# New engine orders in a six-layer attention stage: inverse norms by log and exp, sums on GpSimd, and fewer, wider transfers of values

## The edit

- The inverse norms of q and k (128x16 numbers each) were `pow` on GpSimd, one per half, after a clamp there. Now VectorE clamps both halves in one instruction, ScalarE takes Ln and then Exp with scale -0.5, and VectorE makes one Newton step in three small instructions.
- The sums of the two halves of the rotation, `add_k` and `add_q` (128x1024 numbers each), move from VectorE to GpSimd.
- ScalarE's table sets are loaded by hand throughout the program, in place of a dummy activation or an automatic load. In the layers there are two loads a tile: the GELU set, and a set that has both Ln and Exp.
- The values are laid out by 8 transfers a tile, each of which writes 32 rows of v to the two blocks that read them, in place of 14 to 16. For this the two halves of a stack swap places in every second block: keys are read in swapped order there and the mask is swapped to match.
- All four lists are new.

```diff
-def scalar_bring(e, C, junk, function):
-
-    e.activation(junk[:], C["minus_half"], function)
+def scalar_load(e, functions):
+
+    e.preload_act_table_set(functions)
...
         self.qk = sbl("lay_qk", [P, 2 * INNER7])
         self.v = sbl("lay_v", [P, 2, INNER7])
-        self.blocks = sbl("lay_v_blocks", [P, WT, BLOCKS7, H7 // 2, DK7])
+        self.blocks = sbl("lay_v_blocks", [P, WT * BLOCKS7, H7 // 2, DK7])
...
     "tensor": (
-        "T0:-1 gate:-2 V0:-1 v1:0 T1:-1 v0:0 value:-2 V1:-1 mlp:-2 x:1 out:-1 rk0:1 shift:-1 kT0:0 qT0:0 rk1:1 S0:0 mlpT:-1 "
-        "kT1:0 rq1:1 qT1:0 rq0:1 S1:0"
+        "x:1 kT0:0 shift:-1 rk1:1 qT0:0 rk0:1 S0:0 qT1:0 kT1:0 rq1:1 mlpT:-1 rq0:1 S1:0 T0:0 gate:-1 v1:1 V0:0 value:-1 T1:0 "
+        "v0:1 V1:0 mlp:-1 out:0"
     ),
     "scalar": (
-        "O0:-1 C1:-1 O1:-1 v1:0 v0:0 x:1 bring:0 rk0:1 kT0:0 qT0:0 rk1:1 square_k:1 kT1:0 E0:0 qT1:0 rq1:1 mlpT:-1 rq0:1 square_q:1 "
-        "C0:0 E1:0 gate:-1"
+        "x:1 kT0:0 qT0:0 rk1:1 rk0:1 square_k:1 qT1:0 kT1:0 E0:0 mlpT:-1 rq0:1 rq1:1 square_q:1 C0:0 E1:0 gelus:-1 O0:0 "
+        "gate:-1 C1:0 exps:1 log:1 O1:0 seed:1 v1:1 v0:1"
     ),
     "vector": (
-        "M1:-1 squares_q:0 D1:-1 N1:-1 straight_q:0 add_q:0 value:-2 straight_k:0 mlp:-2 add_k:0 scale_k:0 out:-1 scale_q:0 "
-        "shift:-1 moments:-1 normalize:-1 M0:0 squares_k:1 D0:0 N0:0"
+        "straight_k:1 D0:0 N0:0 M1:0 squares_k:1 D1:0 N1:0 squares_q:1 value:-1 clamp:1 straight_q:1 newton:1 mlp:-1 scale_k:1 "
+        "out:0 scale_q:1 shift:0 moments:0 normalize:0 M0:1"
     ),
     "gpsimd": (
-        "clamp_q:0 root_q:0 bias:-1 table:2 eps:-1 rstd:-1 turned_k:1 clamp_k:1 turned_q:1 root_k:1"
+        "rstd:-1 table:1 turned_k:1 bias:-1 add_k:1 turned_q:1 add_q:1 eps:0"
     ),
 }
...
@@ -1681,21 +1688,17 @@
                     e.wait_ge(s["values_psum"], NU * (n - WT) + NU)
                 elif n == 0:
                     e.wait_ge(s["first_zeroed"], 1)
+                if n >= 2 and a < WT - 1:
+                    e.wait_ge(s["values_psum"], NU * (n - 2) + NU)
                 for r in range(2):
                     wait_read(e, ("v", r, n))
-                    v = lb.v[:, n % 2, 512 * r:512 * (r + 1)]
-                    own, before = slice(DK7 * r + WIN, DK7 * r + SPAN), slice(DK7 * r, DK7 * r + WIN)
                     for b in range(BLOCKS7):
-                        src = v[WIN * b:WIN * (b + 1)]
-                        e.dma_start(lb.blocks[own, a, b].rearrange("p h d -> p (h d)"), src).then_inc(s[f"laid{a}"], 16)
-                        if b < BLOCKS7 - 1:
-                            e.dma_start(lb.blocks[before, a, b + 1].rearrange("p h d -> p (h d)"), src).then_inc(s[f"laid{a}"], 16)
-                if a < WT - 1:
-                    if n >= 2:
-                        e.wait_ge(s["values_psum"], NU * (n - 2) + NU)
-                    for r in range(2):
-                        e.dma_start(lb.blocks[DK7 * r:DK7 * r + WIN, a + 1, 0].rearrange("p h d -> p (h d)"),
-                                    lb.v[P - WIN:, n % 2, 512 * r:512 * (r + 1)]).then_inc(s[f"laid{a}"], 16)
+                        o = DK7 * r + WIN * ((b + 1) % 2)
+                        k = BLOCKS7 * a + b
+                        readers = slice(k, min(k + 2, WT * BLOCKS7))
+                        src = lb.v[WIN * b:WIN * (b + 1), n % 2, 512 * r:512 * (r + 1)]
+                        e.dma_start(lb.blocks[o:o + WIN, readers].rearrange("p b h d -> p b (h d)"),
+                                    src.unsqueeze(1).to_broadcast([WIN, readers.stop - readers.start, 512])).then_inc(s[f"laid{a}"], 16)
             for t in range(WT):
...
-                            keys = at(n) * P + WIN * b
-                            mm = e.matmul(pair[WIN * b:WIN * (b + 1), odd, j * SPAN:(j + 1) * SPAN],
-                                          lb.qT[r, 4 * i + j, n % 2, WIN * b:WIN * (b + 1)], lb.kT[r, 4 * i + j, keys:keys + SPAN],
+                            keys = lb.kT[r, 4 * i + j, at(n) * P + WIN * b:at(n) * P + WIN * b + SPAN].rearrange("p (t k) -> p t k", t=2)
+                            mm = e.matmul(pair[WIN * b:WIN * (b + 1), odd, j * SPAN:(j + 1) * SPAN].rearrange("p (t k) -> p t k", t=2),
+                                          lb.qT[r, 4 * i + j, n % 2, WIN * b:WIN * (b + 1)], keys[:, ::-1] if b % 2 else keys,
                                           start=False, stop=True, skip_group_check=True)
                 mm.then_inc(s["scores_psum"], 1)
...
                     e.wait_ge(s[f"squares_ready_{what}"], n)
                 e.activation(lb.sq[:, part_of[what]], lb.raw[:, part_of[what]], ACT.Square).then_inc(s[f"sq_ready_{what}"], 1)
+            def log(n):
+                e.wait_ge(s["norms2_ready"], n + 1)
+                e.activation(lb.logs[:], lb.norm2[:, n % NORM_BUFFERS], ACT.Ln).then_inc(s["logs_ready"], 1)
+
+            def seed(n):
+                e.wait_ge(s["logs_ready"], n + 1)
+                if n >= 1:
+                    e.wait_ge(s["rnorms_ready"], n)
+                e.activation(lb.seeds[:], lb.logs[:], ACT.Exp, scale=-0.5).then_inc(s["seeds_ready"], 1)
+
             def gelu(n):
                 slot = ("gate", 0, n)
...
                 if what == "gate":
                     gelu(n)
-                elif what == "bring":
-                    scalar_bring(e, C, nb.junk, ACT.Exp)
+                elif what == "exps":
+                    scalar_load(e, "natural_log_exp_and_others")
+                elif what == "gelus":
+                    scalar_load(e, "gelu_and_others")
+                elif what == "log":
+                    log(n)
+                elif what == "seed":
+                    seed(n)
                 elif what.startswith("square"):
                     square(what[-1], n)
...
+            def newton(n):
+
+                r, k = lb.seeds[:], n % NORM_BUFFERS
+                e.wait_ge(s["seeds_ready"], n + 1)
+                e.scalar_tensor_tensor(lb.rest[:, 0], r, -0.5, r, ALU.mult, ALU.mult).then_inc(s["newton_step"], 1)
+                e.wait_ge(s["newton_step"], 2 * n + 1)
+                e.tensor_tensor(lb.rest[:, 1], lb.rest[:, 0], lb.norm2[:, k], ALU.mult).then_inc(s["newton_step"], 1)
+                e.wait_ge(s["newton_step"], 2 * n + 2)
+                e.scalar_tensor_tensor(lb.rn[:, k], lb.rest[:, 1], 1.5, r, ALU.add, ALU.mult).then_inc(s["rnorms_ready"], 1)
+
+            def clamp(n):
+                for what in "kq":
+                    e.wait_ge(s[f"squares_ready_{what}"], n + 1)
+                e.tensor_scalar(lb.norm2[:, n % NORM_BUFFERS], lb.ss[:, n % NORM_BUFFERS], 1e-24, None, ALU.max).then_inc(s["norms2_ready"], 1)
+
             by_head = lambda ap: ap.rearrange("p (c j) k -> p c j k", c=2)
...
-            def clamp(what, n):
-                e.wait_ge(s[f"squares_ready_{what}"], n + 1)
-                h, k = heads_of[what], n % NORM_BUFFERS
-                e.tensor_scalar(lb.norm2[:, k, h], lb.ss[:, k, h], 1e-24, None, ALU.max).then_inc(s[f"norm2_ready_{what}"], 1)
-
-            def root(what, n):
-                h, k = heads_of[what], n % NORM_BUFFERS
-                e.wait_ge(s[f"norm2_ready_{what}"], n + 1)
-                e.tensor_tensor(lb.rn[:, k, h], lb.norm2[:, k, h], half.to_broadcast([P, H7]), ALU.pow).then_inc(s[f"rnorm_ready_{what}"], 1)
-
...
+            e.memset(lb.blocks[:, 0], 0.0).then_inc(s["first_zeroed"], 1)
+            whole = {"table": table, "eps": eps, "rstd": rstd, "bias": bias}
...
+    swapped = ((np.arange(P) // WIN % 2)[:, None] * WIN + np.arange(SPAN)[None]) % SPAN
+    addl("band_masks", np.concatenate([np.take_along_axis(m, swapped, 1) for m in (np.where(nothing_before, MASKED, band), band)], 1))
```

More of the change, by code:

```diff
@@ L68, in __init__ @@
     def __init__(self, sb):
-        self.junk = sb("norm_junk", [P, 1])
         self.r = sb("norm_sum", [P, NT, D])
@@ L267, in _ @@
             def _(e):
+                scalar_load(e, "sigmoid_and_others")
                 e.wait_ge(s["w_loaded"], 16)
@@ L308, in _ @@
                 e.sem_inc(s["scan_done"], 1)
-                scalar_bring(e, C, nb.junk, ACT.Exp)
+                scalar_load(e, "exp_and_others")
                 scalar_copy_next(e, s, next_xT, (ps[0], ps[5]))
@@ L390, in scalar_sines @@
     e.activation(b.mag[:], W["L1_log_decay"], ACT.Sigmoid).then_inc(s["mag_ready"], 1)
+    scalar_load(e, "trig_and_small")
     e.wait_ge(s["rest_ready"], 1)
@@ L643, in _ @@
                 e.activation(ex[:], lg[:], ACT.Exp).then_inc(s["exp_ready"], 1)
+                scalar_load(e, "silu_and_others")
                 e.wait_ge(s["gate_psum"], 1)
@@ L790, in _ @@
                     e.activation(hid[:, c], ps[1 + c % 2][:], ACT.Silu, bias=W["L1_b_mlp1"][:, c:c + 1]).then_inc(s["mlp_ready"], 1)
-                scalar_bring(e, C, nb.junk, ACT.Gelu)
+                scalar_load(e, "gelu_and_others")
                 scalar_copy_next(e, s, xT, (ps[0], ps[7]))
@@ L1553, in __init__ @@
```

(30 more changed lines are left out.)

## The computation

```python
DIM, DEPTH, HEADS, DIM_HEAD, WINDOW, QK_SCALE = 128, 6, 16, 64, 32, 8.0

def l2norm(t):
    return t / jnp.maximum(jnp.linalg.norm(t, axis=-1, keepdims=True), 1e-12)

def local_attention(q, k, v):      # each block of 32 queries sees its own 32 keys and the 32 before
    ...
    bk2, bv2 = (look(bk), look(bv))
    sim = jnp.einsum('bhwie,bhwje->bhwij', bq, bk2) * QK_SCALE
    sim = jnp.where(mask, -jnp.finfo(sim.dtype).max, sim)
    attn = jax.nn.softmax(sim, -1)
    out = jnp.einsum('bhwij,bhwje->bhwie', attn, bv2)

def attn_layer(x, Wqkv, qs, ksc, Wo):
    q, k, v = jnp.split(x @ Wqkv, 3, -1)      # then split into heads
    q = l2norm(q) * qs
    k = l2norm(k) * ksc
    q = q * cos * scale + rotate_half(q) * sin * scale
    k = k * cos * inv + rotate_half(k) * sin * inv
    return local_attention(q, k, v) @ Wo

def ffn_layer(x, g, bln, W1, b1, W2, b2):
    xn = (x - mu) / jnp.sqrt(var + 1e-05) * g + bln
    a, gate = jnp.split(xn @ W1 + b1, 2, -1)
    return a * jax.nn.gelu(gate, approximate=False) @ W2 + b2

for i in range(DEPTH):
    x = attn_layer(shift_tokens(x), ...) + x
    x = ffn_layer(shift_tokens(x), ...) + x
```

## Where the time went without the edit

| What | Value |
|---|---|
| median time (lowest to highest) | 715.96 us (715.51 to 717.27) |
| the profiled execution's own time | 716.33 us |
| its span on the slowest core, core 3 | 714.3 us (699.1 to 714.3 us over the cores) |
| busy over the span: PE, DVE, ACT, POOL | 84%, 70%, 58%, 46% |
| the chain that ended last: DVE, PE, SyncE's queue, DMA | 18%, 16%, 10%, 4% of the span |
| values laid out (`lay_v_blocks<-lay_v`) | 276 transfers of 64.0 KB, 2.0 us to landing (median) |
| PE busy in slices from 340 to 690 us | 308.31 of 350 us |

### Profiler output for the unedited kernel

How to read it: one execution, slowest core, us unless ns; L and a number is a source line. 1 busy time by engine, 2 the same in 40 slices (tenths; PEclk the granted TensorE clock), 3 DMA queues, 4 the chain that set the end, 5 groups by cost and what they waited for, 6 DMA issues and landing times.

```text
span 714.3 us, 18445 instructions; the slowest of 8 cores (699.1 to 714.3 us)
## 1 busy us (share of the span) xinstructions
PE 600.2 (84%) x7436; PEld 395.4 (55%) x7436; DVE 499.4 (70%) x1015; ACT 416.8 (58%) x817; POOL 331.2 (46%) x264
## 2 busy tenths in 40 slices
PE   5279798879999989965888988999898999898874
PEld 1144454535666666623566665666565666666663
DVE  5965444386774524545889887788887788899853
ACT  3322123259789922233677877677686777778740
POOL 1243211241220011055877777478578477776702
PEclk9599989999999999986999998999998999999976
DMA  8005000072211000052262163225125321211210
GB/s 266 38 2 217 1 0 1 0 203 75 60 27 35 2 1 0 1 167 54 51 198 52 51 180 86 61 58 193 43 51 171 102 61 51 50 46 47 54 47 11
DMA packets 18756, 50.23 MB, mean 70 GB/s; under 512 B 5680, under 2 KB 6704, under 8 KB 17520
## 3 DMA queue, kind: packets, MB, share of 16 engines
q1 hardware_dynamic: 17952, 34.62, 17.8%
q10 hardware_dynamic: 720, 14.44, 5.9%
HBM read 27.22 MB, written 0.20 MB: 38 GB/s over the span
## 4 chain that ended last, share of the span: by engine, by line
DVE 18%; PE 16%; SPq 10%; DMA 4%; issue 3%; ACT 3%; POOL 2%; DVEq 0%; POOLq 0%; ACTq 0%
PE banks L1738 6%; SPq L1690 5%; SPq L1692 5%; DMA lay_v_blocks<-lay_v 4%; DVE lay_qk L1940 4%; PE banks L1810 3%; DVE lay_squares L1928 3%; PE banks L1768 2%; DVE lay_qk L1924 2%; DVE lay_max L2002 2%; DVE lay_scores L2006 2%; DVE lay_qk L1934 2%; PE banks L1749 2%; PE banks L1791 1%; DVE lay_sum L2012 1%
## 5 line engine op out<-in xcount | busy, mean ns | idle before, releaser
L1738 PE MATMUL banks<-lay_weights,lay_xT 128*128 128x512 f32 x216 | 120.2, 644 | 2.1 <-ACT lay_xT L1838 2.1
L2071 POOL TENSOR_TENSOR lay_rnorm<-lay_norm,constants_sb 128x16 f32<-128x16 f32 x36 | 121.1, 3364 | 1.5
L2054 POOL TENSOR_TENSOR lay_turned<-lay_raw,lay_table 128x1024 f32<-128x1024 f32 x36 | 85.2, 2367 | 37.4 <-ACT lay_raw L1846 32.6
L100 POOL TENSOR_SCALAR norm_veps<-norm_moments 128x2 f32<-128x2 f32 x20 | 4.4, 222 | 144.2 <-DVE norm_moments L537 120.1
L1744 PE MATMUL banks<-constants_sb,lay_qk 128*128 128x128 f32 x288 | 46.9, 289 | 16.4 <-DVE lay_qk L1940 16.4
L1846 ACT ACTIVATE lay_raw<-banks 128x512 f32<-128x512 f32 x72 | 43.0, 598 | 23.2 <-PE banks L1738 19.7
L1940 DVE TENSOR_TENSOR lay_qk<-lay_qk,lay_rnorm 128x1024 f32<-128x1024 f32 x36 | 48.5, 1348 | 7.1 <-DVE lay_x_mlp L1962 3.6
L1810 PE MATMUL banks<-lay_probT,lay_v_blocks 64*64 64x32 f32 x2304 | 42.4, 224 | 12.9 <-DMA lay_v_blocks<-lay_v 11.3
L1744 PEld LDWEIGHTS banks<-constants_sb,lay_qk 128*128 128x128 f32 x288 | 35.4, 151 | 30.7 <-issue 20.6
L1810 PEld LDWEIGHTS banks<-lay_probT,lay_v_blocks 64*64 64x64 f32 x2304 | 38.9, 139 | 18.7 <-issue 11.9
L1177 DVE TENSOR_REDUCE att_max<-banks 128x1 f32<-128x384 f32 (+3 forms) x48 | 28.9, 602 | 28.8 <-PE banks L1050 27.4
(11 more groups left out here) (331 smaller groups left out, 1417.3 us busy)
## 6 DMA issues: line engine op xcount, KB each, us to landing
lay_v_blocks<-lay_v SPq DMA_DIRECT2D x276, 64.0 KB, 2.0
lay_weights<-layers ACTq DMA_DIRECT2D x5, 2820.0 KB, 11.8
weights_later_sb<-weights_later SPq DMA_DIRECT2D x1, 3787.5 KB, 13.0
lay_weights<-layers SPq DMA_DIRECT2D x1, 2820.0 KB, 13.5
weights_sb<-weights SPq DMA_DIRECT2D x1, 2636.5 KB, 14.5
att_queries<-att_rotated SPq DMA_DIRECT2D x28, 64.0 KB, 2.0
att_keys<-att_rotated SPq DMA_DIRECT2D x26, 64.0 KB, 2.0
early_sb<-early SPq DMA_DIRECT2D x1, 1592.0 KB, 18.8
```

What stands on the lines that cost most here:

```text
L1738: mm = e.matmul(out[:], lb.xT[:, at(n) * P:(at(n) + 1) * P], W(n, "qkv")[:, 512 * c:512 * (c + 1)], start=True, stop=True)
L2054: e.tensor_tensor(halves(lb.part[:, part_of[what]]), halves(lb.raw[:, part_of[what]])[:, :, ::-1], sin.unsqueeze(1).to_broadcast([P, H7, 2 ...
L2071: e.tensor_tensor(lb.rn[:, k, h], lb.norm2[:, k, h], half.to_broadcast([P, H7]), ALU.pow).then_inc(s[f"rnorm_ready_{what}"], 1)
```

## Expected

No single engine sets the pace; TensorE's 18.1 of 20.6 us a tile is a floor. Waits of 0.7 and 0.4 us vanish, 0.25 us is new: 0.85 us a tile, 14 us over 17 tiles, 716 to 702 us, range 690 to 716.

## Measured

Run time went up by 7.8%.

The changed kernel takes 771.28 us (median; 770.4 to 774.48) against 716.31 us before in the same series: ratio 1.0779, 95% interval 1.0752 to 1.0807. It is 55 us slower.

A forecast was written before the change was run, and what follows sets the result against it.

The forecast's parts named there:

- The change takes 1.6 us a tile off VectorE: VectorE in the layers: loses two sums of 1.22 us, gains a clamp and three Newton instructions at about 0.2 us each.
- GpSimd has 2 us a tile less, so it isn't the limit: GpSimd in the layers: loses two powers of 3.33 us, gains two sums priced at 2.37 us, about 2 us less.
- The wait for the values vanishes, 0.7 us a tile: TensorE before the value products: its 11.3 us wait for the values' layout over the stretch, 0.7 us a tile, vanishes.
- Part of the waits for VectorE, 0.4 us a tile, vanishes: TensorE in the layers: of its waits for VectorE (divided probabilities: 0.6 us a tile), 0.4 us a tile vanishes.
- TensorE has the same products, so its 18.1 us a tile stay: TensorE in the layers: unchanged products make 18.1 us a tile a floor, so at most 2.5 us a tile returns.
- 0.25 us of new waits a tile: Between the engines that now share the norms: new waits cost 0.25 us a tile, set against the gains.
- The way to slower that it named: VectorE waiting for GpSimd's sum of q and ScalarE's seed, plus shared-operand slowing: 1.7 against 1.1 us gained, 726 us; slower 0.14.

## Review

### Why the prediction was wrong

The prediction forecast 702 us, 14 us faster; it became 771.3 us, 55 us slower. The main cause: the rotated sums on GpSimd, and the new places of its other long readers, put GpSimd's reads of SBUF beside VectorE instructions that read two operands from SBUF, and those stand still until GpSimd's instruction ends. The stop that cost most was at the first division of a round (VectorE's product of the first unit's probabilities with the reciprocals of their row sums), 2.30 us in place of 0.69: TensorE waited for it for 1.5 to 2.9 us in 16 of 17 rounds, and its clock was lowered in 18 stretches of 4 us or more, most of them beside this wait. Two waits added on GpSimd, so that its sum of k starts behind the first division and its product of q with the sine table (the rotated product) behind the second, with all work left where it was, brought the kernel from 771.3 to 734.5 and 736.6 us; the division was back at 0.69 us. With all these meetings taken apart, the sums on VectorE again and its list reordered, it took 723.8 us.

- **"The change takes 1.6 us a tile off VectorE": the step that failed.** The two sums left, and the four small instructions cost 0.17 to 0.19 us each, as priced, when nothing stood beside them. But VectorE's busy time went from 17.6 to 20.0 us a round, since four of its instructions were drawn out by some 4.7 us in all in the round looked at: the first division from 0.69 to 2.30 us, the first Newton instruction from 0.19 to 2.00, the product of k with the cosine table (the straight product) from 1.22 to 1.99, a subtraction of 128x64 numbers from 0.28 to 0.75. Work can't be taken from one engine's sum and added to another's when the two can't run it side by side.
- **"GpSimd has 2 us a tile less, so it isn't the limit": true and beside the point.** A sum took 2.35 us (priced at 2.37), and GpSimd's busy time fell from 14.4 to 12.5 us a round. But what left was two powers of 3.3 us, beside which divisions, products and sums of VectorE ran at full speed, and what came was two sums that hold VectorE for their whole length. By busy time GpSimd got lighter; by what it does to its neighbour, heavier.
- **"The wait for the values vanishes, 0.7 us a tile": right.** TensorE's idle time in front of the value products went from 12.7 to 0.0 us, and the transfers left the chain that ended last; eight issues of SyncE took 5.4 us, where fifteen had taken 9.2. But no run shows that it made a round shorter: with every drawn-out instruction back at its length a round was 20.86 us, and the shortest of any run 20.72, against 20.14 to 20.55 before the change.
- **"Part of the waits for VectorE, 0.4 us a tile, vanishes": wrong.** TensorE's wait for the divided probabilities rose from 9.6 to 39.4 us, by the stretched division. With the two waits on GpSimd, which keep the division clear of it, the wait was 18.8 us, still twice what it had been.
- **"TensorE has the same products, so its 18.1 us a tile stay": wrong.** Its busy time rose to 19.3 us a round, at a clock that fell in 18 stretches in place of two to four; with the two waits on GpSimd it was 18.1 us again.
- **"0.25 us of new waits a tile": mis-sized.** The wait for ScalarE's seed alone was 8.8 us over 15 rounds, 0.6 us a round; VectorE's standing still beside GpSimd was 4.7 us a round.
- **The way to slower that it named** (VectorE waits for the sum of q and for ScalarE's first guess of the inverse norms, the seed, and the two engines slow each other on shared operands) was of the right kind, but was priced at 1.7 us a tile and given a chance of 14%. The new lists alone show the meetings: each of GpSimd's sums waits for a straight product, and what stands behind the two straight products in VectorE's list is the first division and the Newton step.

Leaving the Newton step out of the changed kernel took 1.2 us, some 20 us in all, off its round of 23.6; the standing still passed to the scaling of k and q, which went from 1.22 to 1.97 us in the mean. So the longer chain of norms was a lesser part. Of the 55 us, 47.5 came back with the meetings gone. Some 8 us remained that no run explains. The small norm instructions that VectorE has in the place of GpSimd (0.74 us a round), the new order of the lists, and a wait for ScalarE's exponentials that came with the reordered list of that very run (13.2 us over 350) are candidates, and none was taken back by itself.

### What to carry to other kernels

Before moving work from VectorE to GpSimd, list which instructions of each read two operands from SBUF and look in the timeline at what they will lie beside; price an overlap of two such as the sum of both, and put GpSimd's long readers beside VectorE's reductions and its instructions that read PSUM. Then ask who waits for the instruction that stands still: with two waits added on GpSimd, VectorE still stood 3.8 us a round in place of 4.5, but no longer at the division, and a round was 2.3 us shorter. If a kernel must keep them, one wait that holds GpSimd back until the critical instruction is done can be worth more than the work moved: here two such waits gave back some 35 us. A small instruction that shows ten times its usual length, as the first Newton instruction did here, may be standing behind something; look at what GpSimd runs beside it.

### What the runs showed of the hardware

- VectorE's product of 128x512 numbers from SBUF with a broadcast SBUF operand (the division above) took 0.69 us alone and 2.11 to 2.32 us when GpSimd was inside its sum of 128x1024 numbers; reductions and instructions with a PSUM operand kept 0.69 and 1.21 us in the same overlap. In reverse, GpSimd's addition of a bias (0.45 us) took 1.44 us, and its rotated product 2.82 us in place of 2.37.
- One operand from SBUF is no safeguard: the clamp of 128x32 numbers on VectorE took 0.17 us alone and 0.65 to 0.67 us in 16 of 17 rounds in which it started inside GpSimd's rotated product; it ended as that one did.
- TensorE's granted clock fell from full to half for about 3.5 us behind a wait of 2.81 us; in 17 rounds of the changed kernel it fell in 18 stretches, and with the two waits on GpSimd in five.
- GpSimd's power of 128x16 numbers takes 3.3 us and hardly touches this: divisions at 0.69 us and products at 1.22 us ran beside it. So an instruction's length on GpSimd didn't tell here how long it kept VectorE out.
- When one stop is cleared, the next instruction of the same kind inherits it: the first Newton instruction (1.89 us), then the second (2.34 us) or the scaling (1.97 us).
